# Linear attention on one core: k by rows turned on TensorE from k by features, in place of a second projection

**Trace summary.** One profiled execution on the slowest core, in us unless ns is written; L12 is line 12 of the kernel. 1 busy time (PEld: TensorE's weight loads), 2 busy tenths in 40 slices (PEclk: granted clock), 3 DMA queues, 4 the chain that ended last, 5 costly groups with the idle time before them and its releaser, 6 DMA issues.

```text
span 376.2 us, 5024 instructions
## 1 busy us (share of the span) xinstructions
PE 358.5 (95%) x1772; PEld 298.7 (79%) x1772; DVE 278.7 (74%) x554; ACT 234.7 (62%) x417; POOL 64.9 (17%) x101
## 2 busy tenths in 40 slices
PE   8999988499999999999999999999999999999993
PEld 4888876387878788888888997778888888888892
DVE  4339889968999579667695549977949958667775
ACT  2052564567777985768878227647778677786821
POOL 1113564611222001001001011000001001000023
PEclk9999999989999999999999999999999999999997
DMA  7999978880218766676854311304774955970002
GB/s 235 403 256 245 308 204 317 258 355 1 88 53 255 228 190 203 191 207 172 260 169 112 113 58 63 126 3 123 213 220 134 287 150 153 269 218 2 0 30 90
DMA packets 27839, 65.47 MB, mean 174 GB/s; under 512 B 2145, under 2 KB 2850, under 8 KB 27426
## 3 DMA queue, kind: packets, MB, share of 16 engines
q0 software_dynamic: 17568, 36.70, 36.1%
q1 hardware_dynamic: 9170, 26.81, 20.1%
q10 hardware_dynamic: 1072, 1.59, 1.2%
HBM read 52.51 MB, written 8.39 MB: 162 GB/s over the span
## 4 chain that ended last, share of the span: by engine, by line
PE 81%; DVE 12%; DMA 2%; ACT 2%; issue 1%; SPq 0%; POOLq 0%; DVEq 0%; POOL 0%; ACTq 0%
PE ps L1402 54%; PE ps L1359 11%; PE ps L1421 7%; DVE stats L846 3%; DMA wout<-in_wout 2%; PE ps L1326 2%; PE ps L1268 1%; PE ps L1281 1%; DVE prep L935 1%; DVE R L1027 1%; DVE res L912 1%; PE ps L1231 1%; PE ps L1227 1%; DVE mv L851 1%; DVE RT L988 1%
## 5 line engine op out<-in xcount | busy, mean ns | idle before, releaser
L1402 PE MATMUL ps<-Z_hi,a_blk 128*128 128x512 f32 x448 | 174.6, 390 | 0.2 <-issue 0.2
L1402 PE MATMUL ps<-Z_lo,a_blk 128*128 128x512 f32 x448 | 174.3, 389 | 0.0
L980 DVE TENSOR_TENSOR Z_lo<-R,Z_hi 128x512 fp32r<-128x512 f32 x128 | 80.6, 686 | 47.9 <-ACT Z_hi L637 47.9
L1402 PEld LDWEIGHTS ps<-Z_hi,a_blk 128*128 128x128 f32 x448 | 84.1, 188 | 18.7 <-issue 1.3
L1402 PEld LDWEIGHTS ps<-Z_lo,a_blk 128*128 128x128 f32 x448 | 84.1, 188 | 17.4
L637 ACT CAST Z_hi<-R 128x512 fp32r<-128x512 f32 x128 | 70.3, 620 | 7.5 <-DVE R L1027 7.4
L694 ACT ACTIVATE R<-ps,scales 128x512 f32<-128x512 f32 x48 | 31.6, 687 | 18.2 <-PE ps L1402 18.1
L1027 DVE SCALAR_TENSOR_TENSOR R<-ps,scales,R 128x512 f32<-128x512 f32 x32 | 23.8, 746 | 12.7 <-ACT R L661 12.7
L504 POOL DMA_DIRECT2D a_blk<-weight_sums x16 | 12.0, 751 | 111.9 <-PE ps L1402 111.8
L661 ACT ACTIVATE R<-ps,scales 128x512 f32<-128x512 f32 x32 | 21.7, 687 | 14.9 <-PE ps L1359 14.6
L1421 PE MATMUL ps<-W_out,Z_lo 128*128 128x256 f32 x128 | 30.8, 283 | 0.0
(11 more groups left out here) (115 smaller groups left out, 477.8 us busy)
## 6 DMA issues: line engine op xcount, KB each, us to landing
a_blk<-weight_sums POOLq DMA_DIRECT2D x16, 1024.0 KB, 5.3
a_blk<-in_ffn_w POOLq DMA_DIRECT2D x12, 1024.0 KB, 5.3
w_orig<-in_ffn_w SPq DMA_DIRECT2D x32, 352.0 KB, 3.3
prep<-in_ffn_w POOLq DMA_DIRECT2D x4, 1024.0 KB, 17.7
weight_sums<-prep SPq DMA_DIRECT2D x2, 2048.0 KB, 10.6
W<-in_ffn_w POOLq DMA_DIRECT2D x1, 2048.0 KB, 13.5
x2T_kept_rows<-x2T_all SPq DMA_DIRECT2D x4, 512.0 KB, 5.1
xT<-in_x_feat SPq DMA_DIRECT2D x3, 512.0 KB, 10.2
```

The costliest lines, as they stand in the source:

```text
L980: nc.vector.tensor_tensor(Z[z][1][:, k, :], raw[:, k, :], Z[z][0][:, k, :].bitcast(F32), ALU.subtract).then_inc(z_ready[z], 1)
L1402: mm = nc.tensor.matmul(ps[:, banks[m], :], a[:, k, m * P:(m + 1) * P], z[part][:, k, :], start=(FRESH[p] and k == 0 and part == 0), stop= ...
```

**Timings so far.**

| what | value |
|---|---|
| time, median of 3 (lowest to highest) | 377.91 us (377.72 to 377.93) |
| profiled execution: own time, span | 377.9 us, 376.2 us |
| granted TensorE clock, mean | 0.99 |
| PE busy | 358.5 us (95%) |
| PE weight loads busy | 298.7 us (79%) |
| VectorE (DVE) busy | 278.7 us (74%) |
| ScalarE (ACT) busy | 234.7 us (62%) |
| GpSimd (POOL) busy | 64.9 us (17%) |

**Task.**

```python
Q = elu(x @ Wq.T) + 1.0          # 2048 x 64
Kf = elu(x @ Wk.T) + 1.0
V = x @ Wv.T
KV_sum = cumsum(Kf[..., :, None] * V[..., None, :], axis=1)
K_sum = cumsum(Kf, axis=1)
num = einsum('bsk,bskm->bsm', Q, KV_sum)
den = einsum('bsk,bsk->bs', Q, K_sum)[..., None]
out = (num / (den + 1e-06)) @ Wo.T
x = layernorm(x + out)
```

**Patch.** K by rows is no longer projected. The by-rows projection writes v alone (64 columns instead of 128), and four transposes per chunk on TensorE turn `kT` into the same PSUM columns where k by rows stood. They wait for VectorE's ELU of that chunk. ScalarE no longer makes exp and relu of k by rows but copies the turned k to `kv1`; VectorE's third ELU is gone. The turn of chunk n + 1 stands in TensorE's order behind the numerators of n and ahead of the cross-attention of n; that of chunk 0 ahead of the first scores. The state's increments now wait for the copy as well. A placeholder keeps all other tiles at their addresses.

```diff
-                e_k = sb("e_k", [P, TT, KH])
-                r_k = sb("r_k", [P, TT, KH])
+                sb("to_wqkv", [P, 2 * TT * KH])
...
                 act.wait_ge(kv_done, m + 1)
-                nc.scalar.activation(e_k[:, :, :], kv_ps[:, :, 0:KH], ACT.Exp)
-                nc.scalar.activation(r_k[:, :, :], kv_ps[:, :, 0:KH], ACT.Relu)
...
+            def copy_k(m):
+
+                act.wait_ge(k_turned, m + 1)
+                nc.scalar.copy(kv1[m % 2][:, :, 0:KH], kv_ps[:, :, 0:KH]).then_inc(k_copied, 1)
...
                 nc.scalar.copy(numT[0:KH + 1, :], numT_ps).then_inc(num_copied, 1)
+                if not last:
+                    copy_k(n + 1)
...
             qkv_parts(0)
+            copy_k(0)
...
-                nc.vector.scalar_tensor_tensor(k[0:KH, :], e_qk[KH:P, :], 1.0, r_qk[KH:P, :], ALU.min, ALU.add)
-                dve.wait_ge(kv_acted, m + 1)
-                nc.vector.scalar_tensor_tensor(kv[:, :, 0:KH], e_k[:, :, :], 1.0, r_k[:, :, :],
-                                               ALU.min, ALU.add).then_inc(elu_made, 1)
+                nc.vector.scalar_tensor_tensor(k[0:KH, :], e_qk[KH:P, :], 1.0, r_qk[KH:P, :], ALU.min, ALU.add).then_inc(elu_made, 1)
...
                     pe.wait_ge(kv_acted, m)
+                    pe.wait_ge(k_copied, m)
...
-                        mm = nc.tensor.matmul(kv_ps[:, t, :], xT[m % 2][:, k, t * P:(t + 1) * P], wqkv[:, k, KH:3 * KH],
+                        mm = nc.tensor.matmul(kv_ps[:, t, KH:2 * KH], xT[m % 2][:, k, t * P:(t + 1) * P], wqkv[:, k, 2 * KH:3 * KH],
                                               start=(k == 0), stop=(k == DK - 1))
                 mm.then_inc(kv_done, 1)
+
+            def turn_k(m):
+
+                pe.wait_ge(elu_made, m + 1)
+                pe.wait_ge(kv_acted, m + 1)
+                for t in range(TT):
+                    mm = nc.tensor.transpose(kv_ps[:, t, 0:KH], kT[m % 2][0:KH, t * P:(t + 1) * P], ident[0:KH, 0:KH])
+                mm.then_inc(k_turned, 1)
...
+                pe.wait_ge(k_copied, n + 1)
                 for t in range(TT):
                     mm = nc.tensor.matmul(delta_ps[:, t, :], kv[:, t, 0:KH], kv[:, t, KH:2 * KH + 1], start=True, stop=True)
...
                 qkv(n + 1)
                 numerators(n)
+                turn_k(n + 1)
                 cross_attention(n, 0)
                 attended(n, 0)
                 scores(n + 1)
...
                     pe.wait_ge(kv_acted, n + 2)
+                    pe.wait_ge(k_copied, n + 2)
                     transposes(n - 2)
...
                     pe.wait_ge(dve_consts, 1)
+                    pe.wait_ge(ident_made, 1)
+                    turn_k(0)
                     scores(0, first=True)
```

More of the change, by code:

```diff
@@ L267, in decoder_layer @@
         wvo_copied, qk_acted, kv_acted, u_copied = sem("wvo_copied"), sem("qk_acted"), sem("kv_acted"), sem("u_copied")
+        k_turned, k_copied = sem("k_turned"), sem("k_copied")
         num_copied, x2T_copied = sem("num_copied"), sem("x2T_copied")
@@ L834, in elu @@
                     dve.wait_ge(num_done, m - 1)
-                q, k, kv = qT[m % 2], kT[m % 2], kv1[m % 2]
+                q, k = qT[m % 2], kT[m % 2]
                 nc.vector.scalar_tensor_tensor(q[0:KH, :], e_qk[0:KH, :], 1.0, r_qk[0:KH, :], ALU.min, ALU.add)
-                nc.vector.scalar_tensor_tensor(k[0:KH, :], e_qk[KH:P, :], 1.0, r_qk[KH:P, :], ALU.min, ALU.add)
-                dve.wait_ge(kv_acted, m + 1)
-                nc.vector.scalar_tensor_tensor(kv[:, :, 0:KH], e_k[:, :, :], 1.0, r_k[:, :, :],
-                                               ALU.min, ALU.add).then_inc(elu_made, 1)
+                nc.vector.scalar_tensor_tensor(k[0:KH, :], e_qk[KH:P, :], 1.0, r_qk[KH:P, :], ALU.min, ALU.add).then_inc(elu_made, 1)
             def moments(which, n, src, tiles=range(TT), place=None):
```

**After the run.** New time over old: 1.0165, so slower.

The changed kernel takes 383.77 us (median of 4, 382.77 to 386.08) against 377.92 us, or 5.85 us more by the medians. The ratio over all executions is 1.0165, 95% interval 1.0115 to 1.0214 (the medians alone give 1.0155). A second set of four executions of the same kernel gave 384.98 us (383.08 to 385.99) against 378.12 us. The kernel before agrees with itself within 0.8 us, the changed one spreads over about three; that spread is part of the finding.

The account below looks back on a forecast made before the run. The prediction took chunks two to four of the attention as bound in turn by PE and DVE, with a hand-over in program order setting the end. Losses of 0.6 + 2.25 + 0.4 = 3.25 us gave 381.2 us, range 379.6 to 382.6.

Parts of the forecast that it names:

- the place of the turn: TensorE's order in the attention: the larger term, PE halting for DVE's k by features; +2.25 us chunk 1, +0.4 chunk 2.
- The halt of chunk 1: PE ahead of chunk 1's cross-attention: halts some 1.9 us for k by features, putting DVE's reciprocal 2.25 us later.
- Chunk 2, the step that failed: Chunk 2's reciprocal at 53.2 against 52.94 us by the same sum, with the mask delayed too: +0.4 us.
- The turn's own price: Four transposes on PE in each chunk: they add 0.3 to 0.45 us per chunk.
- Up to the first reciprocal: Up to 30 us: two turns added, one projection behind the first wait shrinks, DVE's and ACT's savings repaid in waits: +0.6 us.
- the prediction's sum: Whole attention up to the gates, nothing given back on the way: 0.6 + 2.25 + 0.4 = 3.25 us lost.
- The projection: By-rows projection on PE: sixteen pieces, load-bound at 0.10 to 0.11 us each, so 0 to 0.2 us saved per chunk.

**Why the direction was right and the size too small.**

The prediction said slower, by 3.3 us, in a range of 379.6 to 382.6 us; 383.77 lies above it. The main cause of the measured outcome is the place of the turn (the four transposes of k) in TensorE's order, as it said, but that costs more than its waiting.

**The main cause.** TensorE executes in order. The turn needs k by features, and VectorE, which has no idle time there in the kernel before, has that ready 1.9 us (chunk 1) and 1.8 us (chunk 2) after TensorE gets to it. Behind the turn stand cross-attention and the output projection, for which VectorE waits next. So each engine waits for the other in turn. The first halt comes through whole: between VectorE's k by features and its reciprocal, TensorE's delay adds 2.50 us. The second is mostly hidden as long as the clock holds, since VectorE has two long sums to do: 0.59 us more at its reciprocal in the execution without a fall of the clock. The kernel before with this one wait added, and none of the new work, took 380.20 us, 2.3 us more. The changed kernel with the turn placed behind the output projection, with the same instructions, took 381.24 instead of 383.77 us; with one small copy of VectorE moved as well, 379.49 us, 1.4 us above the kernel before in the same set. So the order of the same instructions is worth 4.3 us, 2.5 of them by the turn's place alone. A part of the other 1.8 the kernel before might win too by moving its copy, which was not run.

**The halt of chunk 1, right.** Predicted 1.9 us of halt and 2.25 us for VectorE's next step; measured 1.89 and 2.50. The sum was made as one should: when the producer finishes, plus each piece that stands behind the wait, compared with when the consumer started before.

**Chunk 2, the step that failed.** Predicted +0.4 us by the sum of the pieces behind the halt. Measured +2.27 us at the reciprocal and 0.43 more at the mask, of which 0.24 came back: 2.46 in all. The sum priced the pieces behind the halt at full clock. In the profiled execution the granted clock fell from 1.00 to 0.50 (2.4 to 1.2 GHz) about 1 us behind the second halt, and cross-attention and the output projection took 3.15 + 1.33 us instead of 1.93 + 0.87: 1.68 us. An execution of the same kernel without that fall lost 0.78 us in chunk 2, and 4.55 us in the whole attention instead of 6.06. With matmuls of no use put into the halts the clock stayed at 1.00 and the time was 382.43 us. The median lies higher still than that profiled execution (383.77 against 382.77 us): over eight executions the slowest, 385.56 to 386.08 us, had the lowest mean clock, 0.978 and 0.979, against 0.988 to 0.991 in the fastest. The Trainium skill, "TensorE: Matmul & The Clock Gate", section "What's actually happening", says that a hardware block sets the clock by how busy TensorE has been of late. The traces fit that: the fall to 0.50 stood behind a halt of 1.81 us, and with that halt filled the clock was at 1.00. But a halt of 1.80 us in the other execution had no fall behind it, so a halt of this length makes a fall possible and not certain.

**The turn's own price, too low.** Predicted 0.3 to 0.45 us for four transposes. They take 0.39 (0.46 behind a halt), and the pieces around them 0.2 more: cross-attention 1.92 us instead of 1.73 behind the turn of chunk 1, the first scores 1.09 instead of 0.89 behind that of chunk 0. Up to the first reciprocal the loss was 0.92 us where 0.6 had been said, although that execution's weights had landed 0.2 us sooner. To the start of the gates' third slot, where the wait for the attention ends, the prediction's sum was 3.25 us and the profiled execution lost 5.86: of the 2.6 us between, 1.7 are the clock and about 0.9 the turn's price in the three places (0.32 up to the first reciprocal, 0.25 in chunk 1, 0.38 in chunk 2). In the kernel before with the wait alone, cross-attention behind a halt took 1.99 us instead of 1.73, so a part of this price comes with the halt and not with the transposes.

**The projection, right.** It was said to be bound by the load of its stationary operand and to save at most 0.2 us. With half the moving columns its sixteen pieces take 1.73 us instead of 1.78: 0.108 us a piece. The page "TensorE: Matmul & The Clock Gate" of the Trainium skill, section "LDWEIGHTS (loading the stationary operand)", gives a load in ns as its columns over 1.2, by which I estimate 107 ns for these 128; the trace's pace of 108 ns a piece agrees.

**A price nobody had named.** ScalarE's new copy of the turned k waits in its queue ahead of two norms, and so GpSimd's residual add starts later. Where the turn stood behind the output projection, that add ran at the same time as VectorE's copy of the state, and the copy took 1.76 us instead of 0.18. In the change itself the copy escaped this in one profiled execution (0.18 us; the add had ended at 60.88 us, before VectorE came to the copy) and nearly did in the other (0.37).

**Left open.** A pause of 0.42 us between a reciprocal and the residual that uses it, in chunk 1, appeared in four of the five profiled executions with the turn, and not in the two without. No trace names its cause. Nor is it shown in which stretches the clock fell in the slower executions, which were not profiled.

**What to carry to other kernels.**

Before work is put on an engine that looks free, ask when its input is ready and what stands behind it in that engine's order; a transpose that waits for an engine which in turn waits for the work behind the transpose stops both. Put such a step directly ahead of its first reader, and then look at what else its new place holds up. A narrower moving operand saves next to nothing (1.73 us for sixteen pieces instead of 1.78 here) where the stationary load sets the pace, so compare the price of a piece with that of a load first. And when a halt of TensorE is predicted, price what follows it at half the clock as well, and widen the range by that.

**What the runs showed of the hardware.**

- Of the four halts of 1.8 to 1.9 us in the two profiled executions of the changed kernel, one had half a clock behind it (1.68 us on the chain) and three had not. In the kernel before, halts of 1.50 and 1.59 us had none, and the one of 3.60 us ahead of the feed-forward did (0.50 at 76 to 78 us); the executions of the changed kernel spread over 2.9 and 3.3 us in its two sets, those of the kernel before over 0.2 to 0.8 us.
- An f32 copy of 64x65 within SBUF on VectorE takes 0.18 us alone and 1.76 us when it meets GpSimd's f32 add of 128x1024: it ended at 59.93 us, the add at 59.88 us. Two small multiplications of 128x191 on VectorE took 1.85 instead of 0.43 us in the same way, the first of them 1.69 us, to about 59.7 us, and the add ended at 59.63. The Trainium skill, "SBUF — State Buffer", section "Who interferes with whom", calls the ports which the two engines share an exclusive lock, under which the second to come waits for the first to finish; the ends in both cases agree with that.
- Four f32 transposes of k, each from 64x128 to 128x64, cost 0.39 us in the stream of matmuls and about 0.2 us more in what stands around them.
